# Cross-attention kernel: the order of the score-maximum products, and the shape of the tail keys' value product

## The chip, the cores and the metric

The kernel runs on one core of a Trainium2 chip. The metric is the device time of one execution in microseconds (us), as the median of several.

## The reference, cut to what matters

```python
x = x + xattn(layernorm(x), ctx, ctx, Wq, bq, Wk, bk, Wv, bv, Wo, bo)   # x: 1024 x 128, ctx: 6404 x 128
x = x + ffn_block(layernorm(x), ...)                                    # causal attention + 8-expert FFN

# xattn: 16 heads of 8 columns
qh, kh, vh = split(q @ Wq + bq), split(k @ Wk + bk), split(v @ Wv + bv)
attn = softmax(einsum('bhqd,bhkd->bhqk', qh, kh) / sqrt(8))             # 16 x 1024 x 6404
out = einsum('bhqk,bhkd->bqhd', attn, vh) @ Wo + bo
```

The change lies in the cross-attention of 1024 queries over 6404 keys, the first 1200 us of the kernel.

## The kernel before, in words

The 16 heads form 4 groups of 4, the queries 2 halves of 512; a half has 2 quarters of 256. One **pass** v (0 to 15) is one head group and one quarter; two passes make a unit. A pass takes the keys in 50 tiles of 128 and a tail of 4 keys. A **step** (v, kt) is, on TensorE, `score` (L1197, four products of 256 columns in two 64-row halves of the array, keys as weights), on ScalarE two exponentials of 128 x 512 (L704), and `values` of the tile before, kt-1 (L1221, four heads, each 32 columns wide in the array, two instructions each, accumulated in bank 7). The scores of a step use two of three banks (4 to 6), so those of step kt+1 wait until the first exponential of step kt is done; the values wait for the second exponential of their tile.

The exponential needs the maximum of each query over all keys first. So beside the steps of pass v the kernel computes the maxima of pass v+1. Such a **slot** (item "max", L1182) is two products of 512 columns in the same 64-row halves (260 columns in the last of the 13 key chunks: a narrow slot) into a pair of banks, and one VectorE reduction of 128 x 1024 (L999). There are 52 slots a pass, of which 4 are narrow. The bank pairs alternate (a third pair is used only at the start), so a slot waits until the slot two places back is reduced; function `fill` holds that wait, and, if the item two places back was "rows", one more for ScalarE's copy (`shift_rows`):

```python
def fill(n):
    back = 3 if n < USES0 else SLOTS
    if n >= back:
        pe.wait_ge(S["p1_free"], n - back + 1)
        if n - SLOTS < BASE1 and SLOTTED1[n - SLOTS][0] == "rows":
            pe.wait_ge(S["shift_rows"], SLOTTED1[n - SLOTS][1] + 1)
```

After the last slot of a pass come "parts" (VectorE, L884 to L890: the negated maxima in three bf16 parts), then "rows" (TensorE L1231 writes them as rows, ScalarE L745 and VectorE L1010 copy them under the queries). "rows" and "out" (the transposed output of a unit, L1241) use bank pairs as slots do.

At the boundary of two passes TensorE does the last `values`, "end" (L1405: the tail keys' values, one product 128 x 128 by 256 columns, which is two instructions), and "tail" (L1209, the tail keys' scores, in the full array); ScalarE copies the accumulator (L765) and takes the tail's exponential.

In pass 14 the "way" stages 0 to 5 do the output projection, two layernorms and the projections of the next block for the first half of the queries (transposes L1261 and L1277, projections L1269, L1284, L1285; VectorE's layernorm chain, L840 to L878). Stages 2 and 3 are VectorE's alone. In pass 15 there are no more slots of this kind; maxima of the next attention ("m0") take their place from step 8.

Every engine runs the same list ITEMS1, made by `order1`, in order. It places one slot in each step, between scores and values; two in the steps of narrow slots; "rows" three slots into the next pass's maxima. Six slots (LAG) are ahead of the first step.

In the first 117 us the keys are projected chunk by chunk ("kp" on TensorE L1306, "k" on ScalarE L718, "kl" on VectorE L991), stored to DRAM by SyncE's queue and loaded again in the rows that the slots read, beside the slots of pass 0. SyncE's queue works through chunk c's store, then the loading of chunk c-1, in that order; after chunk 11's store and chunk 10's loading it sends out the second half's queries, waits for them, loads two units of queries, stores chunk 12 and loads chunks 11 and 12. The second half's queries come from "ln", "nx", "xt", "q", "ql" of half 1, placed by `halves`.

Of the kernel before, what the change touches and what calls it, by code (L numbers as in the profile page):

```python
# [33 lines left out]
P = 128  # L34
# [7 lines left out]
HG = 4  # L42
NG = H // HG
QH = 512
NHALF = N // QH
UNITS = NG * NHALF
QB = QH // P
PAIRS = HG // 2
# [12 lines left out]
CHUNKS = -(-SK // CW)  # L61
# [7 lines left out]
SLOTS = 2  # L69
AHEAD = 2  # L70
QW = 256
QUARTERS = QH // QW
VB = QW // P
VUNITS = QUARTERS * UNITS
# [5 lines left out]
LAG = 6  # L80
# [3 lines left out]
cwidth = lambda c: min(CW, SK - c * CW)  # L84


def order1():

    key_pieces = lambda c: [("kp", c, 0), ("kp", c, 1), ("k", c)]
    items = [("ln", 0), ("nx", 0)] + key_pieces(0) + [("xt", 0), ("kl", 0)] + key_pieces(1) + [("q", 0), ("ql", 0)]
    items += [("kl", 1)] + key_pieces(2) + [("kl", 2)] + key_pieces(3) + [("kl", 3)]
    halves = {(5, 1): ("ln", 1), (6, 2): ("nx", 1), (6, 3): ("xt", 1), (7, 0): ("q", 1), (7, 2): ("ql", 1)}
    slot = lambda v, i, x: ("max", v, i, VB * (v % QUARTERS) + x // PAIRS, x % PAIRS)
    for c in range(CHUNKS):
        tiles = min(4, KT - 4 * c)
        for x in range(VB * PAIRS):
            items.append(slot(0, c, x))
            if c + 4 < CHUNKS:  # L100
                items += {0: key_pieces(c + 4), 2: [("kl", c + 4)]}.get(x, [])
            if x in (1, 2):
                items += [("vp", c, k) for k in range(tiles)][2 * x - 2:2 * x]
            if x == (2 if tiles > 2 else 1):
                items.append(("v", c))
            if (c, x) in halves:
                items.append(halves[c, x])
    items += [("parts", 0), ("vt", 0)]
    side = [(v, i, x) for v in range(1, VUNITS) for i in range(CHUNKS) for x in range(VB * PAIRS)]
    held = []  # L110

    def take(weight):

        got = []
        while side and weight > 0:
            v, i, x = side.pop(0)
            got.append(slot(v, i, x))
            weight -= 1 if i < CHUNKS - 1 else 0.5
            if (i, x) == (CHUNKS - 1, VB * PAIRS - 1):
                got.append(("parts", v))  # L120
                if v == VUNITS - 1:
                    held.append(("rows", v))
            if (i, x) == (0, 2):
                held.append(("rows", v - 1))
        return got

    items += take(3) + [held.pop()] + take(LAG - 3)
    for v in range(VUNITS):
        for kt in range(KT):
            items.append(("score", v, kt))  # L130
            items += take(1)
            if v == VUNITS - 1:
                items += EARLY_MAXIMA.get(kt, [])
            items += held
            held.clear()
            if kt or v:
                items.append(("values", v, kt - 1) if kt else ("values", v - 1, KT - 1))
            if v and kt == 0:
                items.append(("end", v - 1))
            if kt == 0:  # L140
                items.append(("tail", v))
            if v and v % QUARTERS == 0 and kt == 1:
                held.append(("out", v // QUARTERS - 1))
            if (v, kt) in WAY_AT:
                items.append(("way", WAY_AT.index((v, kt))))
    return items + [("values", VUNITS - 1, KT - 1), ("end", VUNITS - 1), ("out", LAST)]


WAY_PORTS = (0, 1, 4, 5, 6)
WAY_AT = tuple((VUNITS - 2, kt) for kt in (5, 8, 12, 18, 24, 27)) + ((VUNITS - 1, 6),)  # L150
EARLY_FROM = 8


# [190 lines left out]
def build(nc, A):  # L344
    ctx = ExitStack()
    with ctx:
# [7 lines left out]
        ps = ctx.enter_context(nc.psum_tensor("ps", [P, 8, 512], F32))  # L354
        ACC = 7
# [8 lines left out]
        def shared(*tensors):  # L364

            with ExitStack() as held:
# [5 lines left out]
        _, ctxT, K3 = shared(("KS0_below", [P, PAIRS, SK], F32R), ("ctxT", [P, SK], F32),  # L372
                             ("K3", [P, KRING, SPLIT, CW], F32R))
        assert SK + KRING * SPLIT * CW <= PAIRS * SK
        Q20, K20, Q21, _, K21 = shared(("Q20", [P, H // 2, QH], F32R), ("K20", [P, H // 2, QH], F32R),
                                       ("Q21", [P, H // 2, QH], F32R), ("between", [P, B1 - 3 * H * QH], BF16),
                                       ("K21", [P, H // 2, QH], F32R))
# [11 lines left out]
        V = Vf[:, 0:KT * H * VC].rearrange("p (t h c) -> p t h c", t=KT, h=H)  # L389
        V2 = V[:, 0:NB, :, :]  # L390
        VTAIL = sb("VTAIL", [P, NG, P])
# [4 lines left out]
        PTAIL = sb("PTAIL", [P, QH])  # L396
# [34 lines left out]
        rows = {n: sb("r_" + n, [P, D]) for n in ("bv", "bo", "l1w", "l1b", "l2w", "l2b", "bv2", "bo2")}  # L431
# [29 lines left out]
        S = {n: sem(n) for n in names}  # L461
# [24 lines left out]
        for k in POST_PORTS:  # L486
            n = BASE1 + USE2["post", k, 0]
            PORTS[0].append((2 * (n % 2), S["p1_ready"], n + 1, S["p1_free"], n + 1))
            c = len(PORTS[1]) + 1
# [668 lines left out]
        def _(pe):  # L1158
# [140 lines left out]
            for item in ITEMS1:  # L1299
                what, u = item[:2]  # L1300
# [101 lines left out]
                if what == "values":  # L1402
                    values(u, item[2])
                if what == "end":
                    pe.matmul(ps[:, ACC, 0:QW], VTAIL[:, u // QUARTERS // NHALF, :], PTAIL[:, 0:QW], start=False, stop=True,  # L1405
                              skip_group_check=True).then_inc(S["av_done"], 1)
                if what == "out":
                    if u == LAST:
                        pe.wait_ge(S["m0_free"], len(M0))
# [215 lines left out]
```

## Time and profile before

| | us |
|---|---|
| median of 3 runs | 1545.96 (1545.03 to 1553.95) |
| the profiled execution | 1548.34 |
| its span, first to last instruction | 1546.6 |
| TensorE busy | 1417.7 (92%) |
| VectorE busy | 1251.7 (81%) |
| ScalarE busy | 1053.3 (68%) |
| granted TensorE clock, mean | 0.934 |

The span is what the trace covers; busy is the union of an engine's instructions. Matmuls are pipelined and their ends modelled, so the starts are the better guide. PEld is TensorE's weight loads. An idle time in brackets names the instruction that ended it.

### The profile page before, as it was taken

The page shows a single profiled execution, that of the slowest core. Times are in us where ns is not written, and L with a number is a line of the kernel's source. Part 1 is how long each engine was busy: PE and PEld are TensorE (multiplying, and loading weights), DVE is VectorE, ACT ScalarE, POOL GpSimd, SP SyncE. Part 2 cuts the span into 40 slices and gives each one's busy share as a digit, 9 for nine tenths or more (in the row PEclk, how much of TensorE's full clock was granted, in tenths as well). Part 3 has the DMA queues.
Part 4 walks back from the last instruction along what each step waited for, and adds up shares of the span by engine and source line. Part 5 has one row for each costly group of instructions (what it writes and reads, how often), then busy time and mean ns, then how long its engine had stood idle before and what let it go on. Part 6 is the DMA issues. An engine that isn't in the chain of part 4 may idle for free.

```text
span 1546.6 us, 31566 instructions
## 1 busy us (share of the span) xinstructions
PE 1417.7 (92%) x13248; PEld 668.1 (43%) x13248; DVE 1251.7 (81%) x1519; ACT 1053.3 (68%) x1966; POOL 115.9 (7%) x144
## 2 busy tenths in 40 slices
PE   4679999999999999999999999997899787888999
PEld 2444444444444444444444444443444343433343
DVE  4889999999999999999999999998835558733433
ACT  1127888888888888888888888885677434553333
POOL 8005000000000000000000030000010310000000
PEclk7869999999999999999999999999899857877999
DMA  8644000001300000220000000000040050000000
GB/s 293 214 122 90 2 1 8 2 2 25 69 2 1 8 2 2 51 43 2 1 8 2 1 3 2 1 1 1 1 110 2 34 184 1 1 1 1 0 0 14
DMA packets 24883, 50.73 MB, mean 33 GB/s; under 512 B 3973, under 2 KB 8717, under 8 KB 24101
## 3 DMA queue, kind: packets, MB, share of 16 engines
q1 hardware_dynamic: 24036, 47.40, 10.7%
q8 instruction: 104, 1.70, 0.5%
q10 hardware_dynamic: 704, 1.31, 0.2%
q14 instruction: 39, 0.31, 0.1%
HBM read 28.77 MB, written 19.93 MB: 31 GB/s over the span
## 4 chain that ended last, share of the span: by engine, by line
PE 57%; DVE 35%; ACT 2%; issue 2%; DMA 2%; SPq 1%; POOL 0%; ACTq 0%; POOLq 0%; DVEq 0%
DVE PM L999 27%; PE ps L1221 17%; PE ps L1197 14%; PE ps L1182 8%; PE ps L1570 4%; PE ps L1539 3%; PE ps L1528 2%; PE ps L1515 2%; ACT PR L704 2%; PE ps L1487 1%; DVE PM L1127 1%; DMA qparts<-q 1%; PE ps L1405 1%; PE ps L1306 1%; PE ps L1251 1%
## 5 line engine op out<-in xcount | busy, mean ns | idle before, releaser
L704 ACT ACTIVATE PR<-ps 128x512 f32<-128x512 f32 (+2 forms) x1792 | 949.6, 584 | 256.3 <-PE ps L1197 178.0
L999 DVE TENSOR_REDUCE PM<-ps 128x2 f32<-128x1024 f32 (+1 forms) x832 | 973.3, 1184 | 55.5 <-PE ps L1182 40.1
L1221 PE MATMUL ps<-PR,Vf 128*32 128x256 f32 x6400 | 518.6, 394 | 0.6 <-ACT PR L704 0.6
L1197 PE MATMUL ps<-QU,KS 64*128 64x256 f32 x3200 | 407.1, 332 | 4.3 <-ACT PR L704 1.8
L1197 PEld LDWEIGHTS ps<-QU,KS 64*128 64x128 f32 x3200 | 241.0, 186 | 342.9 <-ACT PR L704 324.0
L1182 PE MATMUL ps<-KS,QU 64*128 64x512 f32 (+1 forms) x1664 | 335.7, 405 | 36.1 <-DVE PM L999 23.8
L1221 PEld LDWEIGHTS ps<-PR,Vf 128*32 128x32 f32 x6400 | 129.5, 108 | 188.1 <-ACT PR L704 162.0
L1182 PEld LDWEIGHTS ps<-KS,QU 64*128 64x128 f32 x1664 | 159.9, 190 | 57.9 <-DVE PM L999 36.5
L815 ACT ACTIVATE PR<-ps,b1c 128x512 f32<-128x512 f32 x64 | 43.9, 687 | 87.8 <-PE ps L1539 87.8
L1127 DVE TENSOR_REDUCE PM<-ps 128x2 f32<-128x1024 f32 (+3 forms) x64 | 63.5, 1022 | 27.2 <-PE ps L1487 14.5
L1147 DVE TENSOR_TENSOR PR<-PR,ps 128x512 f32<-128x512 f32 x64 | 42.8, 685 | 51.5 <-ACT PR L815 51.2
L1515 PE MATMUL ps<-Q,K 64*128 64x512 f32 (+3 forms) x192 | 65.3, 517 | 18.3 <-ACT PR L704 17.4
L1570 PE MATMUL ps<-PR,flat 128*128 128x512 f32 x128 | 66.9, 607 | 6.1 <-DVE PR L1147 6.0
L1539 PE MATMUL ps<-XT,flat 128*128 128x512 f32 x128 | 69.1, 626 | 0.0
L661 POOL MEMSET QU<- 3x1024 f32 x10 | 9.5, 946 | 632.8 <-PE ps L1405 632.5
L1515 PEld LDWEIGHTS ps<-Q,K 64*128 64x128 f32 x192 | 32.2, 242 | 55.7 <-ACT PR L704 44.3
L1528 PE MATMUL ps<-PR,Vf 128*32 128x512 f32 (+3 forms) x384 | 53.8, 644 | 2.1 <-POOL PR L690 1.9
L900 DVE RECIPROCAL RD<-ps 128x16 f32<-128x16 f32 x16 | 4.0, 252 | 55.9 <-PE ps L1241 55.9
L1487 PE MATMUL ps<-K,Q 64*128 64x512 f32 (+3 forms) x128 | 37.7, 529 | 5.1 <-DMA Q<-q2parts 4.2
L1570 PEld LDWEIGHTS ps<-PR,flat 128*128 128x128 f32 x128 | 23.6, 191 | 40.1 <-issue 23.8
L718 ACT ACTIVATE K<-ps,cols 128x512 fp32r<-128x512 f32 (+1 forms) x13 | 8.6, 671 | 47.4 <-PE ps L1306 39.9
L667 POOL MEMSET Q<- 32x1024 f32 x16 | 14.5, 946 | 334.9 <-DMA k2parts<-flat 205.1
(163 smaller groups left out, 645.7 us busy)
## 6 DMA issues: line engine op xcount, KB each, us to landing
kparts<-K SPq DMA_DIRECT2D x24, 512.0 KB, 4.3
KS<-kparts SPq DMA_DIRECT2D x6, 1601.0 KB, 14.8
ctxT<-in_ctxT SPq DMA_DIRECT2D x12, 256.0 KB, 5.4
KS<-kparts SPq DMA_DIRECT2D x24, 128.0 KB, 3.9
q2parts<-flat SPq DMA_DIRECT2D x4, 512.0 KB, 3.3
k2parts<-flat SPq DMA_DIRECT2D x4, 512.0 KB, 5.4
Q<-q2parts SPq DMA_DIRECT2D x4, 512.0 KB, 8.0
K<-k2parts SPq DMA_DIRECT2D x4, 512.0 KB, 8.4
```

The costliest lines, as they stand in the source:

```text
L704: act.activation(dst, src, ACT.Exp).then_inc(S["exp_done"], 1)
L815: act.activation(PRf[:, (m % 4) * QH:(m % 4 + 1) * QH], ps[:, m % 4, :], ACT.Gelu, bias=b1c[:, e * FC + c:e * FC + c + 1]).then_inc(S["h_g ...
L999: dve.tensor_reduce(PM[:, 2 * t:2 * t + 2, qb, i], ps[:, bank:bank + 2, 0:cwidth(i)], AX.X, ALU.max)\
L1127: dve.tensor_reduce(PM2[:, 2 * pair:2 * pair + 2, qb, c], ps[:, bank:bank + 2, 0:w], AX.X, ALU.max)\
L1182: x = pe.matmul(ps[:, use_bank(n) + r, 0:cwidth(i)], QU[row, u % 3, t, qb * P:(qb + 1) * P], keys[u // NHALF % 2][row, t, i * CW:i * CW + ...
L1197: i = pe.matmul(ps[:, score_bank(n + r), t * QW:(t + 1) * QW], keys[u // NHALF % 2][row, t, kt * P:(kt + 1) * P], QU[row, u % 3, t, quarte ...
L1221: i = pe.matmul(ps[32 * h:32 * h + 32, ACC, 0:QW], Vf[:, v0:v0 + 32], PRq[:, (KT * v + kt) % QSTEP, h % 2, h // 2, :], start=(kt == 0), st ...
L1487: i = pe.matmul(ps[:, bank + r, 0:w], q2s[half][row, PAIRS * g + t, qb * P:(qb + 1) * P], k2s[c][row, PAIRS * g + t, 0:w], start=True, sto ...
L1515: pe.matmul(ps[:, score_bank(n), c0:QH], k2s[kt // QB][row, PAIRS * g + t, k0:k0 + P], q2s[half][row, PAIRS * g + t, c0:QH], start=True, s ...
L1528: i = pe.matmul(ps[32 * h:32 * h + 32, ACC, c0:QH], Vf[:, v0:v0 + 32], PR[:, a % STEP, h, c0:QH], start=(x == 0), stop=(x == kts2(half) - ...
L1539: pe.matmul(ps[:, m % 4, :], fc1[:, e, c * P:(c + 1) * P], XT[:, half * QH:(half + 1) * QH], start=True, stop=True).then_inc(S["h_psum"], 1)
L1570: i = pe.matmul(ps[:, 6 + half, :], fc2[:, e, c, :], PRf[:, (4 + m % 4) * QH:(5 + m % 4) * QH], start=False, stop=(e == E - 1 and c == FC ...
```

## The change

`order1` places slots by a model of the three engines' times, not one a step. A step may hold a slot after its scores if the pair of banks is free within 0.1 us of the model's TensorE time, and another after its values if the pair is free. "rows", "out" and the "way" stages are placed by the same bookkeeping. "out" comes after the values, from step 2 on and once a pair is free. The key pieces of chunk c+4 move from behind slot x=0 to behind x=2, and "kl" from behind x=2 to behind x=0 of the next chunk; the second half's "nx", "xt", "q" move one to two slots. `WAY_AT` is (5, 8, 11, 16, 21, 24) in place of (5, 8, 12, 18, 24, 27).

"end" becomes four products, one for each head, 32 weight columns wide, in the tile positions of `values`.

The order that results, for passes 4, 13 and 14 (one word a step; | is the values, m a slot, n a narrow slot, P parts, R rows, O out, E end, T tail, W a way stage; what stands ahead of | is between scores and values):

```
before, pass 4:  m|ET m| mO| m| ... m| nn| nnP| m| m| mR| m| m| m|
after, pass 4:   m|ETm m| m| m| m| m| m|O m|m |m |m |m |m m| m| m| m| m|m |m |m |m |m m| m| m| m| m|m |m |m |n |n n| nP|m m| | m| R| m|m |m |m m| m| m| m| m|m |m |m |m |m |m
after, pass 13:  m|ETm m| m| m| m| m| m|n |n n|nP m|m | | m| R|m m| m| m| m| m| m|m |m |m |m |m m| m| ...
before, pass 14: m|ET m| mO| m| m| m|W0 m| m| m|W1 m| m| m| m|W2 ... m| nn| nnPR| | | | | | |
after, pass 14:  |ETm m| m| m| n| n|OW0 n|nP R| |W1 | | |W2 | | | | |W3 | | | | |W4 | | |W5 | | ... |
```

```diff
-    halves = {(5, 1): ("ln", 1), (6, 2): ("nx", 1), (6, 3): ("xt", 1), (7, 0): ("q", 1), (7, 2): ("ql", 1)}
+    halves = {(5, 1): ("ln", 1), (6, 3): ("nx", 1), (7, 0): ("xt", 1), (7, 1): ("q", 1), (7, 2): ("ql", 1)}
...
-            if c + 4 < CHUNKS:
-                items += {0: key_pieces(c + 4), 2: [("kl", c + 4)]}.get(x, [])
+            if x == 0 and 4 <= c + 3 < CHUNKS:
+                items.append(("kl", c + 3))
...
+            if x == 2 and c + 4 < CHUNKS:
+                items += key_pieces(c + 4)
...
+    SWITCH, SCORES, VALUES, EXP, OVER, BACK = 0.183, 0.224, 0.56, 0.494, 0.2, 0.65
+    pe, act, dve, mode = 0.0, 0.0, 0.0, ""
+    free, banks = [0.0] * SLOTS, [0.0] * 3
+
+    def use(item):
+        nonlocal pe, dve, mode
+        pe = max(pe, free[0]) + (SWITCH if mode != "P" else 0.0)
+        mode = "P"
+        if item[0] == "max":
+            columns = cwidth(item[2])
+            pe += columns / 2400
+            dve = max(dve, pe + OVER) + 0.076 + 2 * columns / 960
+        else:
+            pe, mode = pe + (0.2 if item[0] == "rows" else 0.45), ""
+            dve = max(dve, pe + OVER) + 0.65
+        free.append(dve + 0.14)
+        free.pop(0)
+        items.append(item)
...
+    def fits(slack):
+        return side and free[0] <= pe + slack
...
         for kt in range(KT):
+            pe = max(pe + (SWITCH if mode != "P" else 0.0), banks[1]) + SCORES
+            mode = "P"
             items.append(("score", v, kt))
-            items += take(1)
+            for _ in range(2):
+                act = max(act, pe + OVER) + EXP
+                banks.append(act + 0.16)
+                banks.pop(0)
+            if fits(SLACK):
+                take()
...
             if kt or v:
+                pe += VALUES + (0.055 if mode == "P" else 0.0)
+                mode = "V"
                 items.append(("values", v, kt - 1) if kt else ("values", v - 1, KT - 1))
...
+            if outs and kt >= outs[0][0] and free[0] <= pe:
+                use(outs.pop(0)[1])
...
+            if fits(0.0) and side[0][0] == "max":
+                take()
...
-WAY_AT = tuple((VUNITS - 2, kt) for kt in (5, 8, 12, 18, 24, 27)) + ((VUNITS - 1, 6),)
+WAY_AT = tuple((VUNITS - 2, kt) for kt in (5, 8, 11, 16, 21, 24)) + ((VUNITS - 1, 6),)
...
                 if what == "end":
-                    pe.matmul(ps[:, ACC, 0:QW], VTAIL[:, u // QUARTERS // NHALF, :], PTAIL[:, 0:QW], start=False, stop=True,
-                              skip_group_check=True).then_inc(S["av_done"], 1)
+                    for h in range(HG):
+                        i = pe.matmul(ps[32 * h:32 * h + 32, ACC, 0:QW], VTAIL[:, u // QUARTERS // NHALF, 32 * h:32 * h + 32],
+                                      PTAIL[:, 0:QW], start=False, stop=True, skip_group_check=True, tile_position=(0, 32 * h))
+                    i.then_inc(S["av_done"], 1)
```

## Rows read from the trace of the kernel before

**Rows 1.** The page, chain that ended last: shares of the span by engine.

```profile
PE 57%; DVE 35%; ACT 2%; issue 2%; DMA 2%; SPq 1%; POOL 0%; ACTq 0%; POOLq 0%; DVEq 0%
```

**Rows 2.** Timeline, a step with a slot: start us, us, engine line op tiles, count, idle before.

```profile
520.55 0.64 PE L1221 MATMUL ps<-PR,Vf 128*32 128x256 f32 x8
...
521.13 0.50 PE L1197 MATMUL ps<-QU,KS 64*128 64x256 f32 x4
521.36 0.19 PEld L1182 LDWEIGHTS ps<-KS,QU 64*128 64x128 f32 x2
521.48 0.40 PE L1182 MATMUL ps<-KS,QU 64*128 64x512 f32 x2
...
521.80 0.42 PE L1221 MATMUL ps<-PR,Vf 128*32 128x256 f32 x4
```

**Rows 3.** Timeline, a step without a slot, end of pass 14.

```profile
1128.17 0.30 PEld L1197 LDWEIGHTS ps<-QU,KS 64*128 64x128 f32 x4 [0.60 <-ACT PR L704]
...
1128.66 0.64 PE L1221 MATMUL ps<-PR,Vf 128*32 128x256 f32 x8
1128.77 1.09 ACT L704 ACTIVATE PR<-ps 128x512 f32<-128x512 f32 x2 [0.16 <-PE ps L1197]
1129.42 0.19 PEld L1197 LDWEIGHTS ps<-QU,KS 64*128 64x128 f32 x2 [0.60 <-ACT PR L704]
```

**Rows 4.** Timeline of ScalarE, pass 5: steps with narrow slots, with slots, with rows.

```profile
501.67 1.09 ACT L704 ACTIVATE PR<-ps 128x512 f32<-128x512 f32 x2 [0.16 <-PE ps L1197]
503.37 1.09 ACT L704 ACTIVATE PR<-ps 128x512 f32<-128x512 f32 x2 [0.61 <-PE ps L1197]
...
507.11 1.09 ACT L704 ACTIVATE PR<-ps 128x512 f32<-128x512 f32 x2 [0.16 <-PE ps L1197]
509.07 0.59 ACT L745 ACTIVATE QU<-ps 3x512 fp32r<-3x512 f32 x1 [0.87 <-PE ps L1231]
509.98 1.09 ACT L704 ACTIVATE PR<-ps 128x512 f32<-128x512 f32 x2 [0.33 <-PE ps L1197]
511.27 1.09 ACT L704 ACTIVATE PR<-ps 128x512 f32<-128x512 f32 x2 [0.20 <-PE ps L1197]
```

**Rows 5.** Timeline of ScalarE: first exponentials of pass 0, pass 14 (and its step 1), pass 15.

```profile
117.16 1.08 ACT L704 ACTIVATE PR<-ps 128x512 f32<-128x512 f32 x2 [3.19 <-PE ps L1197]
...
1041.52 1.08 ACT L704 ACTIVATE PR<-ps 128x512 f32<-128x512 f32 x2 [0.23 <-PE ps L1197]
...
1043.65 1.09 ACT L704 ACTIVATE PR<-ps 128x512 f32<-128x512 f32 x2
...
1131.33 1.09 ACT L704 ACTIVATE PR<-ps 128x512 f32<-128x512 f32 x2 [0.22 <-PE ps L1197]
```

**Rows 6.** Timeline, pass 14: two queued slots on VectorE, and two waits of TensorE.

```profile
1068.58 2.36 DVE L999 TENSOR_REDUCE PM<-ps 128x2 f32<-128x1024 f32 x2
...
1069.86 0.80 PE L1182 MATMUL ps<-KS,QU 64*128 64x512 f32 x2 [4.76 <-DVE PM L999]
...
1120.55 0.27 PE L1231 MATMUL ps<-identb,C 128*3 128x128 bf16 x2 [2.63 <-DVE C L886]
```

**Rows 7.** Windows: stretch, length, busy (count) by engine, granted clock, DMA.

```profile
1069.90:1080.00 10.10, 10.06 (x84) 4.29 (x84) 7.73 (x17) 5.43 (x10) 0.00 (x0) 0.73 0.00 0
```

**Rows 8.** Timeline of TensorE, pass 14: way stages 1 and 5, and the scores behind.

```profile
1055.06 1.16 PE L1269 MATMUL ps<-wq,XT 128*128 128x128 f32 x8
...
1095.30 1.12 PE L1284 MATMUL ps<-XT,wqkv 128*128 128x512 f32 x2
...
1097.22 0.51 PE L1197 MATMUL ps<-QU,KS 64*128 64x256 f32 x4
```

**Rows 9.** Chain that ended last, first 120 us: start us, us, what.

```profile
81.89 0.67 DVE K L991
...
86.42 5.76 DMA qparts<-q
...
98.96 1.22 PE ps L1182 x4
```

More of the change, by code:

```diff
@@ L108, in order1 @@
     items += [("parts", 0), ("vt", 0)]
[L109 to L125, printed above, removed]
@@ L127, in order1 @@
-    items += take(3) + [held.pop()] + take(LAG - 3)
+    side = []
+    for v in range(1, VUNITS):
+        side += [slot(v, i, x) for i in range(CHUNKS) for x in range(VB * PAIRS)]
+        side.insert(len(side) - CHUNKS * VB * PAIRS + 3, ("rows", v - 1))
+        side.append(("parts", v))
+    side.append(("rows", VUNITS - 1))
+    SWITCH, SCORES, VALUES, EXP, OVER, BACK = 0.183, 0.224, 0.56, 0.494, 0.2, 0.65
+    pe, act, dve, mode = 0.0, 0.0, 0.0, ""
+    free, banks = [0.0] * SLOTS, [0.0] * 3
@@ L128, in order1, with parts, take @@
+    def parts():
+        nonlocal dve
+        while side and side[0][0] == "parts":
+            dve += 1.4
+            items.append(side.pop(0))
+    def fits(slack):
+        return side and free[0] <= pe + slack
+    def take():
+        use(side.pop(0))
+        parts()
+    for _ in range(LAG):
+        take()
+    outs = []
     for v in range(VUNITS):
+        while ("rows", v) in side:
+            take()
         for kt in range(KT):
+            pe = max(pe + (SWITCH if mode != "P" else 0.0), banks[1]) + SCORES
+            mode = "P"
@@ L130, in order1 @@
             items.append(("score", v, kt))
-            items += take(1)
+            for _ in range(2):
[3 more added lines that the diff above has]
+            if fits(SLACK):
+                take()
             if v == VUNITS - 1:
                 items += EARLY_MAXIMA.get(kt, [])
-            items += held
-            held.clear()
             if kt or v:
+                pe += VALUES + (0.055 if mode == "P" else 0.0)
+                mode = "V"
@@ L137, in order1 @@
                 items.append(("values", v, kt - 1) if kt else ("values", v - 1, KT - 1))
-            if v and kt == 0:
-                items.append(("end", v - 1))
             if kt == 0:
+                if v:
+                    items.append(("end", v - 1))
                 items.append(("tail", v))
-            if v and v % QUARTERS == 0 and kt == 1:
-                held.append(("out", v // QUARTERS - 1))
-            if (v, kt) in WAY_AT:
-                items.append(("way", WAY_AT.index((v, kt))))
+                pe, act, mode = pe + 0.9, act + 0.56, ""
@@ new lines, in order1 @@
+                if v and v % QUARTERS == 0:
+                    outs.append((2, ("out", v // QUARTERS - 1)))
+            if outs and kt >= outs[0][0] and free[0] <= pe:
+                use(outs.pop(0)[1])
+            if (v, kt) in WAY_AT:
+                k = WAY_AT.index((v, kt))
+                if k in WAY_PORTS:
+                    use(("way", k))
+                else:
+                    items.append(("way", k))
+                dve += (0.0, 1.6, 5.1, 5.1, 0.0, 1.7, 1.4)[k]
+            if fits(0.0) and side[0][0] == "max":
+                take()
@@ L146, in order1 @@
+    assert not side and not outs
     return items + [("values", VUNITS - 1, KT - 1), ("end", VUNITS - 1), ("out", LAST)]
+SLACK = 0.1
 WAY_PORTS = (0, 1, 4, 5, 6)
-WAY_AT = tuple((VUNITS - 2, kt) for kt in (5, 8, 12, 18, 24, 27)) + ((VUNITS - 1, 6),)
+WAY_AT = tuple((VUNITS - 2, kt) for kt in (5, 8, 11, 16, 21, 24)) + ((VUNITS - 1, 6),)
 EARLY_FROM = 8
```

## The prediction

> **What bounds the kernel now.** I read the page's chain first, then single steps in the timeline, then ScalarE's timeline, whose exponentials mark every step. The chain lies mostly on TensorE, a third on VectorE [rows 1], so the question is which of the two holds a step. A pass is 50 steps; a step is the scores of key tile kt, one Max slot, the values of kt-1. In a step with a slot TensorE goes scores 521.13, slot 521.48, values 521.80 (previous values 520.55): 0.345 + 0.325 + 0.58 = 1.25 us [rows 2]. In a step with no slot the pitch is the same, 1128.17 to 1129.42 [rows 3]: there the scores wait 0.60 us for ScalarE. The loop is exponential (0.60 us) done, scores of the next tile in the bank that it frees, next exponential. Three undisturbed steps, 503.37 to 507.11, give 1.247 each [rows 4]. So two limits coincide: taking the slot out of a step gives nothing back, and a second slot in a step is paid in full. VectorE, which takes 1.13 us a slot when slots are queued (2.36 - 1.23, first of [rows 6]), is the limit only in places: at the end of a pass, and where long VectorE work stands between two slots.
>
> Where the passes lose: passes 0 to 13 run from 117.16 to 1041.52 [rows 5], 924.4 us for 700 steps; 700 x 1.247 is 872.9. The 51 us above it are, per pass: the step with two narrow slots (503.37 - 501.67 = 1.70, 0.45 over), the step with the maxima's rows (509.98 - 507.11 = 2.87, 1.62 over, and 0.04 in the next) [rows 4], the pass boundary (1043.65 - 1041.52 = 2.13, 0.88 over) [rows 5], the output step in every second pass, and some cold steps at the start. Pass 14 takes 1131.33 - 1041.52 = 89.8 us [rows 5], 27 over its 62.4: its slots stand behind the layernorm work of the "way" stages, once for 4.76 us, once again 14 us later, and the rows of pass 15 wait 2.63 us for the parts of the maxima [rows 6]. After the first such stall the clock falls from 2.4 towards 1.2 GHz: 0.73 of full speed over ten us, so a part at either level [rows 7].
>
> **The change part by part.** I took the new order from its code, item by item. In the first 700 steps: 323 have one early slot (between scores and values), 240 one late slot (after the values), 69 two wide slots, 17 two of which at least one is narrow; 9 boundary steps have two, 9 rows steps a late one, and the other 33 none, rows alone or a boundary with one. All slots end at step 6 of pass 14 rather than step 43.
>
> (a) A late slot costs what an early one does, 0.22 us of TensorE, if it shares the shape with the scores behind it: after a slot of 0.213 us of columns the next instruction follows. But the values are now right behind the scores and wait for the second exponential, 0.49 us after the scores [rows 3]. With pitch T they start at 1.735 - T after the scores (1.247 + 0.49 = 1.735), and then need 0.58 + 0.22: T = 1.268, or 0.02 over the old step. 240 x 0.02 = +4.9 us (0 to +10).
> (b) A two-slot step: 0.345 + 0.325 + 0.58 + 0.22 = 1.47, 0.22 over. No row shows it undisturbed; it lies between 0.1 (if the loop hides half) and 0.33 (the full cost of an early slot [rows 2]); I take 0.22, the column time of a slot. 69 x 0.22 = +15.4; the 17 with narrow slots +1.1; the 9 boundary steps +2.0.
> (c) The pairs of narrow slots go: 14 x 0.45 = -6.3.
> (d) Rows: now 1.66 over per pass, 23.2 in all. That time is a wait for VectorE to free the slot two places back, behind the parts. The new order has a step or two without slots ahead. Then a rows step costs ScalarE's copy (0.59 [rows 4], 0.24 above its slack). But in 9 passes the pattern is rows, late slot, then early slot in the next step: the second slot takes the bank of the rows and waits for `shift_rows`. ScalarE copies only after both exponentials, done some 2.2 us after the scores, where TensorE wants the slot at 1.76; the delay shifts that step's values: 0.63 for the pair. 9 x 0.63 + 5 x 0.24 = 6.9, so -16.3 us (-20 to -10).
> (e) Output after the values, not between: -0.18 x 6 = -1.1.
> (f) The tail keys' values. Before, two instructions 128 columns wide follow the values with a change of shape, then the tail's scores in the same shape. After, eight narrow ones continue the shape of the values (0.24 us a batch), and the change of shape comes ahead of the tail's scores. The count of changes stays; 1.07 for 0.92 us: +0.15 a pass, +2.1 in 14 (-0.7 to +3). ScalarE's copy starts some 0.15 earlier, which nobody waits for.
> Passes 0 to 13 together: 4.9 + 15.4 + 1.1 + 2.0 - 6.3 - 16.3 - 1.1 + 2.1 = +1.8 us. They get no shorter, but hold the slots of 37 further steps.
>
> (g) Pass 14. 62.4 for its steps; boundary +1.0; output +0.6; `WAY_AT` 0 directly behind the output, where TensorE waits for VectorE's normalisation and bias (about 1.3) and transposes 0.6: +1.9; rows of pass 15 right behind the parts: VectorE still has the copy, two narrow slots and the parts (1.35) ahead: +1.9; W1 +0.95 (1.09 of work [rows 8], less 0.15 that the loop hides), W4 +0.45, W5 1097.22 - 1095.30 = 1.92 [rows 8], +1.75 net; 0.7 for cold steps after the two waits. In all 71.7 against 89.8: -18.1 us (-22 to -13). No slot stands behind the layernorms any more; late next are the loop and these projections. The earlier W2, W3 and W5 only bring data for pass 15 sooner.
>
> (h) The start. Until 60 us VectorE is the limit and the same work stays. Then the second half's layernorm chain moves one or two slots back, and "kl" of chunk 11 from behind slot (7,2) to behind (8,0). SyncE's queue stores it, then sends the queries out, waits 5.76 us for them, and only then stages chunk 11: today 81.89 to 98.96 [rows 9]. All of that queue moves with "kl" 11: I get 85.5 for it, 3.5 later (two slots 2.3, the query chain inside, less a key projection that no longer delays slot (7,1)). The 1.3 us that VectorE already idles there say that the delay goes through. +3.5 us (0 to +5).
>
> (i) Pass 15: +0.15.
>
> Sum: 1.8 - 18.1 + 3.5 + 0.15 = -12.7 us. The profiled execution (1548.34, span 1546.6) is 2.4 above the median of 1545.96; it would come to 1535.6, the median to 1533.3.
>
> **The Trainium skill on two of these.** In the step the weights of the slot start to load at 521.36, while the score matmuls of the same rows run until 521.63 [rows 2]. The Trainium skill, "TensorE: Matmul & The Clock Gate", Part 3, The mechanism, says that a weight load overlaps matmuls in flight only when the row group differs. By that rule a late slot would expose one more load, as in rival C; the row speaks against it. The other, "TensorEngine Tiling (Array Packing)", Key Properties: a change of tiling mode drains the array. By the rule alone (f) would be exactly nothing, for the number of changes is equal; by the rows it is +2.
>
> **Rivals.** B: a second slot is cheaper than its columns. For it: the scores' weight loads sit idle 0.60 us in a step without a slot [rows 3], and the 0.58 of the values may hold slack. Then (a) is 0 and (b) 5: 15 us less, 1518. Against: the matmuls themselves leave no gap.
> C: the late slot pays a change of shape and the scores behind it pay their own, 0.325 + 0.345 where I have 0.22 + 0.34: 0.105 for each of some 340 late slots, +36 us: 1569, slower. Break-even is 0.04 a slot, 1% slower begins at 0.09. Against it: both are 64-row tiles, and scores to slot, early, costs only 0.12 after the last batch.
> D: the change doesn't do what it says in its model: steps longer than planned leave slots unready or rows waiting as now, or each chunk's keys arrive late at the start (they are staged two slots later, with some 3 us to spare). Rows kept at half their cost, +5, and a start +3 worse: 1541.
>
> **How the numbers follow.** Forecast 0.61 (own range 1526 to 1540), B 0.14, C 0.09, D 0.16. The range 1520 to 1546 takes in forecast and D and part of B. About 1% (15.5 us) is what a measurement of this kernel tells from no change. The forecast lies just inside: a third of it is beyond 1%, so faster 0.34; slower is C, 0.08; same 0.58.
>
> **What would show it.** In the profile after: first pass exponential near 120.6 (h); passes 0 to 13 at 66.2 us each; steps with a late slot 1.27, with two slots 1.47; rows steps under 2 us; boundary 2.3 to 2.5; pass 14 near 72 with no wait on a reduction over 2 us and about 44 steps of 1.25 without a slot. It is wrong if empty steps fall below 1.2 us, since then moving slots forward would be a gain in itself, or if late slots cost over 0.26.

## The result, and the profile after

| | us |
|---|---|
| the changed kernel, median of 9 runs | 1532.45 (1528.54 to 1546.27) |
| the kernel before, 9 runs on the same chip | 1546.14 (1542.56 to 1553.95) |
| ratio | 0.9922, 95% interval 0.9898 to 0.9945 |
| profiled execution of the changed kernel | 1531.04, span 1529.3, granted clock 0.946 |

The change gives 0.8%, 13.7 us between the medians; 1533.3 was forecast. The first page line is the busy time by engine, the second the chain, which answers to [rows 1]:

```profile
PE 1411.1 (92%) x13344; PEld 690.0 (45%) x13344; DVE 1217.1 (80%) x1519; ACT 1053.3 (69%) x1966; POOL 115.3 (8%) x144
...
PE 81%; DVE 8%; ACT 6%; DMA 2%; issue 2%; SPq 1%; POOL 0%; ACTq 0%; POOLq 0%; DVEq 0%
```

VectorE's share of the chain falls from 35% to 8%, and yet the kernel gains 0.8%. A share of the chain says who released whom, not what a release cost: a step with an early slot takes 1.255 us in the mean before and 1.26 after, whoever stands in the chain, and a step without a slot 1.247.

Where the time went is read from ScalarE's first exponentials, as in [rows 5]. Timeline of ScalarE after the change: starts of pass 0, pass 14 and its step 1, pass 15 (start us, us, engine, line, operation, idle before).

```profile
117.40 1.08 ACT L755 ACTIVATE PR<-ps 128x512 f32<-128x512 f32 x2 [1.80 <-PE ps L1248]
...
1048.26 1.08 ACT L755 ACTIVATE PR<-ps 128x512 f32<-128x512 f32 x2 [0.23 <-PE ps L1248]
...
1050.40 1.08 ACT L755 ACTIVATE PR<-ps 128x512 f32<-128x512 f32 x2 [0.28 <-PE ps L1248]
...
1119.06 1.09 ACT L755 ACTIVATE PR<-ps 128x512 f32<-128x512 f32 x2 [0.22 <-PE ps L1248]
```

Read in the same way in every profile (e1 to e11 are the experiments below; pass 15 ends with the start of the second exponential of its last step):

| us | until pass 0 | passes 0-13 | pass 14 | pass 15 | rest | span |
|---|---|---|---|---|---|---|
| before | 117.2 | 924.4 | 89.8 | 68.8 | 346.5 | 1546.6 |
| after | 117.4 | 930.9 | 70.8 | 68.8 | 341.5 | 1529.3 |
| e10, the change again | 119.0 | 931.2 | 70.9 | 68.8 | 349.9 | 1539.7 |
| e1, four products | 119.9 | 924.8 | 90.3 | 68.8 | 351.8 | 1555.6 |
| e2, the order | 119.8 | 930.9 | 70.9 | 68.8 | 344.5 | 1534.9 |
| e3, late slots | 117.8 | 944.1 | 90.0 | 68.8 | 343.2 | 1563.9 |
| e4, double and empty | 121.6 | 956.3 | 89.8 | 68.8 | 343.7 | 1580.1 |
| e8, the same, late between | 126.2 | 938.1 | 89.4 | 68.8 | 344.7 | 1567.3 |
| e5, slots behind rows apart | 119.9 | 928.0 | 72.4 | 68.8 | 340.9 | 1530.0 |
| e6, the old start | 126.0 | 931.3 | 72.4 | 68.8 | 340.9 | 1539.4 |
| e7, another order | 117.1 | 913.6 | 71.7 | 77.4 | 337.3 | 1517.1 |
| e9, e7 with rows apart | 119.1 | 917.7 | 72.4 | 77.0 | 342.2 | 1528.3 |
| e11, e7 with the split early | 119.4 | 913.6 | 72.5 | 68.8 | 341.5 | 1515.9 |

Two columns move by themselves. The same kernel (after, e10) has 341.5 and 349.9 us behind pass 15, and the kernels whose start is that of before (before, e1, e3, e4, e8) reach pass 0 anywhere from 117 to 126 us. Both go with the granted clock. From 30 to 60 us it was 0.50, which is 1.2 GHz throughout, in e6 and e8 (126.0 and 126.2 us), 0.72 in e4 (121.6) and 0.81 to 0.98 in the others (117.1 to 119.9). Behind pass 15 it was 0.81 in e1 and e10 (351.8 and 349.9) and 0.83 to 0.85 in the others (337.3 to 346.5). The middle columns repeat within 0.4 us for kernels of one order, except pass 14 (70.8 to 72.4 for one order). So the change is +6.5 us in passes 0 to 13 and -19.0 in pass 14, -12.5 us in all; the 5 us that the shorter rest seems to give in this profile aren't shown to be its work.

The steps after the change. Timeline of ScalarE in pass 6: an early slot (536.24), two slots (537.49), five late slots (538.95 to 544.02, three of them shown), the step back to an early slot (545.27 to 546.61).

```profile
536.24 1.08 ACT L755 ACTIVATE PR<-ps 128x512 f32<-128x512 f32 x2 [0.16 <-PE ps L1248]
537.49 1.08 ACT L755 ACTIVATE PR<-ps 128x512 f32<-128x512 f32 x2 [0.17 <-PE ps L1248]
538.95 1.09 ACT L755 ACTIVATE PR<-ps 128x512 f32<-128x512 f32 x2 [0.38 <-PE ps L1248]
540.19 1.09 ACT L755 ACTIVATE PR<-ps 128x512 f32<-128x512 f32 x2 [0.16 <-PE ps L1248]
541.49 1.09 ACT L755 ACTIVATE PR<-ps 128x512 f32<-128x512 f32 x2 [0.21 <-PE ps L1248]
...
545.27 1.09 ACT L755 ACTIVATE PR<-ps 128x512 f32<-128x512 f32 x2 [0.15 <-PE ps L1248]
546.61 0.60 ACT L755 ACTIVATE PR<-ps 128x512 f32<-128x512 f32 x1 [0.26 <-PE ps L1248]
```

The steps take 1.25, 1.46, 1.24, 1.30 us, and 1.34 for the one that goes back. Over the 700 steps, the time above 1.247 a step, in us, by kind (a step behind rows counts there; so 64 of 69 two-slot steps stand in their own row):

| | before | after |
|---|---|---|
| boundary | 12.4 (x14) | 14.4 (x14) |
| rows, with the step behind | 23.2 (x14) | 10.9 (x14) |
| two wide slots | | 14.7 (x64) |
| late slot | | 6.9 (x227) |
| first early slot after late ones | | 3.6 (x50) |
| early slot | 4.9 (x624) | 3.1 (x241) |
| narrow slots | 6.4 (x28) | 0.9 (x47) |
| output | 4.7 (x6) | 3.4 (x6) |

The 23 steps that hold no slot at all take 1.247 us each: leaving a slot out gives nothing back, and the prediction's sign of being wrong, an empty step under 1.2, did not come. The five two-slot steps that stand right behind a rows step without a slot take only 1.25 us, since ScalarE's copy had left TensorE time to spare there. So a second slot is paid in full only where both limits coincide.

In the first early slot after late ones the slot waits for VectorE. In the step at 545.27 its weights start to load at 545.02, 0.05 us after the reduction of the slot two places back has ended (544.97); in the median of the other early steps 0.2 us lie between.

Timeline of the two-slot step and the late slot behind it, TensorE's matmuls and weight loads (PEld):

```profile
537.56 0.64 PE L1272 MATMUL ps<-PR,Vf 128*32 128x256 f32 x8
538.12 0.19 PEld L1233 LDWEIGHTS ps<-KS,QU 64*128 64x128 f32 x2 [0.41 <-DVE PM L1050]
538.13 0.50 PE L1233 MATMUL ps<-KS,QU 64*128 64x512 f32 x2
538.23 0.42 PEld L1248 LDWEIGHTS ps<-QU,KS 64*128 64x128 f32 x4
538.46 0.40 PE L1248 MATMUL ps<-QU,KS 64*128 64x256 f32 x4
538.79 0.16 PEld L1272 LDWEIGHTS ps<-PR,Vf 128*32 128x32 f32 x8
538.79 0.64 PE L1272 MATMUL ps<-PR,Vf 128*32 128x256 f32 x8
```

Values, slot, scores, values follow with no gap. Rival C turns on the load between slot and scores. The scores' weights start to load at 538.23, 0.10 us after the slot's two matmuls of 512 columns started in the same rows (538.13; their modelled ends are at 538.63). The Trainium skill, "TensorE: Matmul & The Clock Gate", Part 3, The mechanism, ties such an overlap to a different row group; by that rule each late slot would wait for a load. Here both 64-row halves are running and are loaded at once, as in [rows 2], and the late slots cost 0.03 us.

The step with rows. Timeline of ScalarE, and then TensorE's slot that waits for it:

```profile
558.09 1.09 ACT L755 ACTIVATE PR<-ps 128x512 f32<-128x512 f32 x2 [0.15 <-PE ps L1248]
559.20 0.59 ACT L796 ACTIVATE QU<-ps 3x512 fp32r<-3x512 f32 x1
559.82 1.08 ACT L755 ACTIVATE PR<-ps 128x512 f32<-128x512 f32 x2
561.53 1.09 ACT L755 ACTIVATE PR<-ps 128x512 f32<-128x512 f32 x2 [0.62 <-PE ps L1248]
```

```profile
558.68 0.50 PE L1233 MATMUL ps<-KS,QU 64*128 64x512 f32 x2
559.02 0.40 PE L1248 MATMUL ps<-QU,KS 64*128 64x256 f32 x4
559.94 0.49 PE L1233 MATMUL ps<-KS,QU 64*128 64x512 f32 x2 [0.52 <-ACT QU L796]
560.36 0.64 PE L1272 MATMUL ps<-PR,Vf 128*32 128x256 f32 x8
```

The copy stands between the exponentials with no idle time before or after: this step is ScalarE's, 1.72 us. Then the next slot has waited 0.52 us for the copy (559.94), and its step takes 1.71: a wait on a buffer, as forecast, in a size that wasn't. Before, TensorE waited for VectorE in such a step, 0.39 us ahead of the slot and 0.72 ahead of the rows; those waits are gone (timeline of before, the step from 507.11 in [rows 4]):

```profile
507.41 0.50 PE L1182 MATMUL ps<-KS,QU 64*128 64x512 f32 x2 [0.39 <-DVE PM L999]
...
508.63 0.22 PE L1231 MATMUL ps<-identb,C 128*3 128x128 bf16 x2 [0.72 <-DVE PM L999]
```

Pass 14 after the change, the waits that remain (timeline of TensorE):

```profile
1058.22 0.63 PE L1312 MATMUL ps<-ident,OX 128*128 128x128 f32 x4 [1.56 <-DVE OX L929]
...
1062.43 0.22 PE L1282 MATMUL ps<-identb,C 128*3 128x128 bf16 x2 [1.91 <-DVE C L937]
```

The 4.76 us wait for a reduction [rows 6] has no counterpart; the two steps that stood behind layernorms before took 7.29 and 6.74 us, and now every step from 9 to 20 takes 1.24. TensorE waits 1.56 us for the normalised output and 1.91 for the parts, early in the pass. The granted clock there, where it was 0.73 before [rows 7] (windows: us, busy by engine, clock, DMA):

```profile
1056.00:1066.00 10.00, 6.53 (x80) 4.05 (x76) 6.47 (x16) 4.53 (x10) 0.00 (x0) 1.00 0.01 2
1066.00:1076.00 10.00, 9.03 (x104) 3.65 (x96) 8.76 (x52) 8.74 (x17) 0.00 (x0) 1.00 0.00 1
```

The start: chain that ended last in the changed kernel, against [rows 9] (start us, us, what).

```profile
83.44 0.67 DVE K L1042
...
87.98 5.70 DMA qparts<-q
...
100.59 1.22 PE ps L1233 x4
```

Chunk 11's first slot comes 1.6 us later (98.96 to 100.59), but the first exponential only 0.24. From that slot to the first exponential it is 18.20 us before and 16.81 after: one slot fewer stands ahead of the first scores.

### The profile page after: what moved, and what is told of

It reads as the page before. It is cut to its first block, busy times and chain, and to the rows that moved or that the text cites. A ratio compares the mean times of both kernels' runs of the same rounds, so it can differ in the third digit from the quotient of the medians.

```text
span 1529.3 us, 31755 instructions
## 1 busy us (share of the span) xinstructions
PE 1411.1 (92%) x13344; PEld 690.0 (45%) x13344; DVE 1217.1 (80%) x1519; ACT 1053.3 (69%) x1966; POOL 115.3 (8%) x144
## 3 DMA queue, kind: packets, MB, share of 16 engines
q8 instruction: 105, 1.72, 0.5%
q10 hardware_dynamic: 704, 1.31, 0.2%
## 4 chain that ended last, share of the span: by engine, by line
PE 81%; DVE 8%; ACT 6%; DMA 2%; issue 2%; SPq 1%; POOL 0%; ACTq 0%; POOLq 0%; DVEq 0%
PE ps L1272 26%; PE ps L1248 19%; PE ps L1233 17%; ACT PR L755 5%; PE ps L1623 3%; PE ps L1592 3%; DVE PM L1050 3%; PE ps L1581 3%; PE ps L1568 2%; DVE PM L1178 1%; PE ps L1540 1%; DMA qparts<-q 1%; PE ps L1292 1%; DMA Q<-q2parts 1%; PE ps L1302 1%
## 5 line engine op out<-in xcount | busy, mean ns | idle before, releaser
L1050 DVE TENSOR_REDUCE PM<-ps 128x2 f32<-128x1024 f32 (+1 forms) x832 | 939.3, 1181 | 44.1 <-PE ps L1233 35.0
L1233 PE MATMUL ps<-KS,QU 64*128 64x512 f32 (+1 forms) x1664 | 374.5, 449 | 30.4 <-DMA QU<-qparts 10.7
L1248 PE MATMUL ps<-QU,KS 64*128 64x256 f32 x3200 | 370.3, 309 | 12.5 <-ACT PR L755 4.7
L1248 PEld LDWEIGHTS ps<-QU,KS 64*128 64x128 f32 x3200 | 251.9, 185 | 218.1 <-ACT PR L755 202.2
L1568 PE MATMUL ps<-Q,K 64*128 64x512 f32 (+3 forms) x192 | 65.2, 518 | 19.8 <-ACT PR L755 19.5
L718 POOL MEMSET Q<- 32x1024 f32 x16 | 14.4, 946 | 299.3 <-DMA k2parts<-flat 167.7
L781 ACT ACTIVATE Vf<-ps 128x512 f32<-128x512 f32 (+1 forms) x13 | 7.5, 579 | 42.8 <-PE ps L1380 42.8
```

Source lines behind the costliest of these rows:

```text
L1050: dve.tensor_reduce(PM[:, 2 * t:2 * t + 2, qb, i], ps[:, bank:bank + 2, 0:cwidth(i)], AX.X, ALU.max)\
L1233: x = pe.matmul(ps[:, use_bank(n) + r, 0:cwidth(i)], QU[row, u % 3, t, qb * P:(qb + 1) * P], keys[u // NHALF % 2][row, t, i * CW:i * CW + ...
L1248: i = pe.matmul(ps[:, score_bank(n + r), t * QW:(t + 1) * QW], keys[u // NHALF % 2][row, t, kt * P:(kt + 1) * P], QU[row, u % 3, t, quarte ...
L1568: pe.matmul(ps[:, score_bank(n), c0:QH], k2s[kt // QB][row, PAIRS * g + t, k0:k0 + P], q2s[half][row, PAIRS * g + t, c0:QH], start=True, s ...
```

## The experiments

Ratios are to the kernel before, run beside each, with 95% intervals; e1 to e11 are shortened names of the labels.

**e1 and e2: the two parts apart.** e1 is the kernel before with the four products of "end" and nothing else of the change, e2 the change with the one product in their place.

> The kernel before with one edit, the tail keys' values as four products. Theory of the forecast: one batch more in the values' shape, +0.15 us a pass boundary, +2.3 us in all, boundary step 2.28. What the trace of after suggests (its boundary step with one slot takes 2.14, before it was 2.13): nothing, +0.1 us in all, boundary step 2.13 to 2.14. Rival, that a change of tile shape is saved: -0.18 a boundary, step 1.95, -3 us.

Measured: 1544.82 us, ratio 0.999 (0.9964 to 1.0016). The 13 boundaries with one early slot take 2.12 to 2.14 us before and 2.12 to 2.15 in e1: nothing, not +0.15 each.

> The changed kernel with the tail keys' values as one block product again: the new order alone. If the four products do nothing, it equals the changed kernel within 1 us: about 1531 to 1533, 13 to 15 us under before, boundary steps of 2.37 and 2.14 as there. If the four products carry part of the gain, it is 3 us or more above the changed kernel. Its stretch behind the last exponential of pass 15, which the change doesn't touch, tells whether the 5 us that the changed kernel's profile is shorter there (341.5 against 346.5) belong to the change (then again 341 to 342) or to the clock of one execution (then anything from 339 to 347).

Measured: 1536.87 us, ratio 0.9942 (0.9916 to 0.9968); passes 0 to 13 930.9 and pass 14 70.9, as in the changed kernel. The order is the whole effect that the profiles show.

**e3: all slots late.** The slots of steps 1 to 39 of passes 0 to 13 stand behind the values, in the kernel before (cut):

```diff
-            items += take(1)
+            got = take(1)
+            late = 1 <= kt < 40 and v < 14
+            items += [] if late else got
...
+            if late:
+                items += got + held
```

> The kernel before, but in steps 1 to 39 of passes 0 to 13 the one slot stands behind the values, not between scores and values: 546 late slots. Theory of the forecast: steps alternate between 1.25 and 1.29, mean 1.268, +0.02 each, +11 us in all, plus about 1 us for the changes between early and late; 1558. Rival C (change of shape on both sides of a late slot): 0.105 each, +57 us, 1603. Rival, that only the place and not the wait counts: +0.

Measured: 1565.31 us, ratio 1.0149 (1.0097 to 1.0201). 540 steps with a late slot at 1.274 us, +0.027 each (six more stand in output steps). Passes 0 to 13 rise by 19.8 us rather than 11 to 12: the rest is in the pairs of narrow slots behind late ones (2.13 to 2.15 us for 1.70) and in the change back to early (1.31 to 1.36), steps in which VectorE is still behind. Rival C would have made it 57.

**e4 and e8: what a two-slot step costs.** Both make four double steps a pass and leave a slot out three steps later. In e8, whose edit this is (cut), the slots between are late:

```diff
-            items += take(1)
+            phase = (kt - 6) % 8 if v < 14 and 6 <= kt < 34 else 9
+            items += [] if phase in (1, 2, 3) else take(1)
...
+            if phase in (0, 1, 2):
+                items += take(1)
```

> The kernel before, but four times in each of passes 0 to 13 a step has two slots and the third step behind it none: 56 pairs, the count of slots ahead the same. Theory of the forecast: the step with two takes 1.47, the empty one 1.247 like any other, so +0.22 a pair, +12.5 us, 1558.5. Rival, the placing model's view: an empty step is shorter (1.02 to 1.08) and pays for the double, so +0.05 a pair or less, 1546 to 1549.

Measured: 1580.9 us, ratio 1.0219 (1.0189 to 1.025): passes 0 to 13 +31.9 where 12.5 was expected. The double step is 1.47 and the empty one 1.25, as stated, but the step behind the double takes 1.59. Timeline of e4: ScalarE from the double step on, then TensorE's slot behind it.

```profile
404.60 1.09 ACT L707 ACTIVATE PR<-ps 128x512 f32<-128x512 f32 x2 [0.16 <-PE ps L1200]
406.07 1.09 ACT L707 ACTIVATE PR<-ps 128x512 f32<-128x512 f32 x2 [0.38 <-PE ps L1200]
407.66 1.08 ACT L707 ACTIVATE PR<-ps 128x512 f32<-128x512 f32 x2 [0.50 <-PE ps L1200]
408.91 1.09 ACT L707 ACTIVATE PR<-ps 128x512 f32<-128x512 f32 x2 [0.17 <-PE ps L1200]
```

```profile
406.07 0.18 PEld L1185 LDWEIGHTS ps<-KS,QU 64*128 64x128 f32 x2 [0.30 <-DVE PM L1002]
```

The third slot waits for VectorE's reduction of the slot two places back; the values stand behind it. e8, run later, asks whether that wait is the cause:

> As the run with 56 doubles, each followed by an empty step (33 us over before, as the step right behind a double took 1.60), but the two steps behind the double have their slot late, then the empty one. Theory: the 0.35 is the third slot's wait for the pair of banks that VectorE still reads, since it follows the second by 0.57 us; with the late place it follows by a full step and waits for nothing: double 1.47, the step behind it 1.25, +0.25 in all per double, +14 us over before. Rival, that a double costs 0.57 whatever follows, as VectorE must make the time good: +33 us again.

```profile
403.56 1.08 ACT L707 ACTIVATE PR<-ps 128x512 f32<-128x512 f32 x2 [0.16 <-PE ps L1200]
405.03 1.09 ACT L707 ACTIVATE PR<-ps 128x512 f32<-128x512 f32 x2 [0.38 <-PE ps L1200]
406.28 1.08 ACT L707 ACTIVATE PR<-ps 128x512 f32<-128x512 f32 x2 [0.16 <-PE ps L1200]
```

Measured: 1565.15 us, ratio 1.0111 (1.0071 to 1.0152); passes 0 to 13 +13.7 (expected 14). The double costs 1.47, and the late slot behind it 1.25 (timeline above, the same place). So the wait of the third slot is the cause of the 0.35 us, and the late slots of the changed kernel are the price at which its doubles don't wait.

**e5 and e6: the rows, and the start.** e5 moves each of the two slots behind "rows" one place on, e6 restores the places of before in the first 117 us. The edit of e5 (cut):

```diff
+        if kinds == ["rows", "values", "max", "score", "max", "values"]:
+            _, a, m1, b, m2, c = items[n:n + 6]
+            items[n + 1:n + 6] = [a, b, m1, c, m2]
```

> The changed kernel; in the 9 passes where rows is followed by a late slot and that by an early one (1.72 and 1.71 us for the two steps) the late slot moves behind the next scores and the early one behind the next values, so the rows step has no slot and the next has two. Theory (the second slot waits for ScalarE's copy of the rows, which runs behind both exponentials and delays the next by 0.47): 1.72 and 1.25 as in the 5 passes that have this already, -0.46 each, -4 us in all. Rival, that VectorE's backlog sets these steps: the wait moves one step on, within 1 us of the changed kernel.

Measured: 1531.57 us, ratio 0.992 (0.9883 to 0.9956). Rows 1.72, the step behind 1.25 rather than 1.71, the next 1.34, as there an early slot follows a late one again; passes 0 to 13 are 2.9 us shorter than after the change, where 4 was expected. The medians can't tell the two kernels apart; the steps do.

> The changed kernel with the key pieces and the second half's steps of the first 117 us in their places before the change. The forecast had the new places at +3.5 us, so -3.5 here. The trace of the changed kernel has chunk 11's first slot 1.6 us later than before (100.59 against 98.96), so -1.6 at that point, and chunk 11's low parts at 81.9. The first exponential (117.2 to 121.6 in five profiles so far, by the clock in the cold stretch before it) won't tell it.

Measured: 1532.78 us, ratio 0.9908 (0.9872 to 0.9945), as the changed kernel within the intervals. The passes are the same. Chunk 11's first slot was expected 1.6 us earlier and came 8.6 us later (109.18), the first exponential at 125.99: the clock of 0.50 hides what the edit did, and the expectation is neither borne out nor refuted. From the slot to the exponential it is 16.81 us, as after the change, so those 1.4 us belong to the order and not to the places in the start.

**e7, e9 and e11: an order from the measured prices.** e7 pays for few doubles and keeps most slots early: 11 wide two-slot steps in passes 0 to 13 in place of 69, 177 late slots in place of 227, rows six steps behind the parts. The 36 slots that are left run beside pass 14, where the steps of `SKIP`, beside its VectorE work, have none. `order1` is written anew and `WAY_AT` is (6, 9, 12, 19, 25, 28); of the edit, the constants:

```diff
+ROWS_AFTER = 6
+DOUBLES = [(v, 12) for v in range(11)]
+SKIP = (4, 10, 15, 16, 17, 22, 23, 24, 30)
```

> An order of its own from the step prices: slots one a step and early; the four narrow ones two a step in two steps; 11 doubles in all instead of 69, each followed by late slots and no early one; after parts late slots until rows, seven steps on, with no early slot behind them; no empty steps in passes 0 to 13; in pass 14 slots left out where VectorE has its layernorm chains, and rows of pass 15 seven steps behind its parts. Starts and the tail product as in the changed kernel. By the measured prices passes 0 to 13: 872.9 + boundaries 11.4 + rows 14 x 0.47 + outputs 3.5 + doubles 2.4 + late steps 4.5 + changes late to early 2.2 + cold and other 4.8 = 908 (930.9 in the changed kernel); pass 14 about 70 (70.8). 23 us under the changed kernel, 1509. Rival, that VectorE (some 60 of 65 us a pass) is so near its limit that slots wait without the empty steps: passes stay at 66 and the whole within 5 us of the changed kernel.

Measured: 1520.68 us, ratio 0.9862 (0.9823 to 0.9901), the interval just touching that of the changed kernel. Passes 0 to 13 take 913.6 us, 17.3 less than after the change, pass 14 71.7 though 36 slots run beside it; but pass 15, whose own order is unchanged, takes 77.4. The time is 12 us above the expected 1509: pass 15 is 8.6 us and passes 0 to 13 are 5.6 us over. Its slots behind rows still waited (1.99 us a rows step). e9 takes those apart, and it also puts the way stages 1 to 5 earlier, on the theory that a late stage holds pass 15:

> The own order with two corrections from its trace. Rows: no slot in its step (1.72), two in the next (1.25), one early in the next but one (1.34), in place of rows with a late slot behind late slots (1.99 and the change back to early): -3.6 us in passes 0 to 13, 910. The way stages of pass 14 earlier, at steps 6, 8, 9, 10, 20, 23 and the slots left out behind them in one stretch, so that the next attention's rows are stored and loaded before step 8 of pass 15, which waited 7 us: pass 14 about 70, pass 15 68.8 in place of 77.4. 14 us under the first own order, 25 under the changed kernel: 1507. Rival, that the wait in pass 15 has another cause than the late way stage: pass 15 stays at 77, 1517.

Measured: 1530.05 us, ratio 0.9913 (0.9882 to 0.9944). This missed the expected 1507 by 23 us. The rows steps are as expected, 1.72 and 1.25, but twelve steps take 1.89 where early slots begin again and VectorE is behind, passes 0 to 13 are 4 us longer than in e7 and not 3.6 shorter, and pass 15 stays at 77.0: the late way stages weren't the cause. What holds pass 15 is in e7's timeline: VectorE's rows copy and the subtraction that makes the low parts of the next attention's queries and keys, SyncE's stores and loads of them, and TensorE's first product with them.

```profile
1099.73 0.70 DVE L1026 CAST QU<-ps 3x512 fp32r<-3x512 f32 x1 [4.82 <-PE ps L1247]
1100.46 1.29 DVE L971 TENSOR_TENSOR flat<-flat 128x512 fp32r<-128x512 f32 x2
```

```profile
1101.25 0.91 SPq L540 DMA_DIRECT2D q2parts<-flat  x2
1102.20 2.20 SPq L540 DMA_DIRECT2D k2parts<-flat  x2
1106.26 1.35 SPq L540 DMA_DIRECT2D Q<-q2parts  x2
1110.13 0.80 SPq L540 DMA_DIRECT2D K<-k2parts  x2
```

```profile
1119.30 0.48 PE L1397 MATMUL ps<-K,Q 64*128 64x128 f32 x2 [5.45 <-issue]
```

The subtraction was ready to run since way stage 5, whose casts start at 1076.63, but stands on VectorE's queue behind "rows" of pass 15, which e7 puts near the end of pass 14; 18 us of stores and loads hang on it. e11 is e7 with that one step moved ahead (the whole edit):

```diff
-                yield
+                if half:
+                    yield
                 for t, f, parts in (("q2", fq, qparts2), ("k2", fk, kparts2)):
                     dve.wait_ge(S[t + "_h"], half + 1)
                     dve.tensor_tensor(parts[:, 1, :], f, parts[:, 0, :].bitcast(F32), ALU.subtract).then_inc(S[t + "_l"], 1)
+                if half == 0:
+                    yield
```

> The order of e7_own_order, with one thing moved: for the first half of the next attention, VectorE's two subtractions that make the low part of its queries and keys run right behind the casts of way stage 5, no longer at the head of stage 6. In e7_own_order they start at 1100.46 us, behind the rows copy of pass 15 (1099.73), the stores are issued at 1101.25 and the loads at 1106.26 and 1110.13, and TensorE's first product of the next attention starts at 1119.30, after 5.45 us without work. The theory: this queue on VectorE, and the 18 us of stores and loads behind it, are the whole of the wait. Then the stores start some 25 us earlier, the step of the first product takes about 1.4 us in place of 8.35, pass 15 is 68.8 us again in place of 77.4, passes 0 to 13 stay at 913.6 (+-2), and the time is about 1512 (1508 to 1516), a ratio of about 0.979 to the kernel before. The rival: the wait belongs to the free pair of banks, or to what else the first product of the next attention waits for; then pass 15 stays at 77 us, though the stores are early, and the time at 1520.

Timeline of e11, SyncE's queue, and TensorE at the first product:

```profile
1080.52 0.91 SPq L540 DMA_DIRECT2D q2parts<-flat  x2
...
1089.22 0.80 SPq L540 DMA_DIRECT2D K<-k2parts  x2
```

```profile
1116.83 0.22 PE L1400 MATMUL ps<-K,Q 64*128 64x128 f32 x2
```

Measured: 1518.51 us, ratio 0.9815 (0.977 to 0.9861). The stores start 20.7 us earlier, nothing waits, the step takes 1.42 us instead of 8.35 and pass 15 68.79. That settles the cause of the 8.6 us in pass 15. The time is 6 us above the expected 1512, outside the range given: in its profile the start is 2.3 and the rest 4.2 us longer than in e7's, the two columns that move by themselves, and pass 14 0.8. It is the fastest of the kernels here, though its interval and e7's overlap.

**e10: the changed kernel once more,** for the spread of the columns.

> The changed kernel itself, beside the own order on one chip. Passes 0 to 13 at 931, pass 14 at 71 (72.4 where the clock falls after the waits at its start), pass 15 at 68.8; what lies before the first exponential and behind the last one of pass 15 by the clock: 117 to 126 and 338 to 352 as in the profiles so far.

Measured: 1535.19 us, ratio 0.9927 (0.9891 to 0.9963); the row in the table.

## Why the prediction held, and where its steps missed

The mechanism was the forecast one: no gain in the passes, and the stalls of pass 14 removed. That the time came out within 1 us (1532.45 for 1533.3) is luck. Passes 0 to 13 cost 6.5 us where 1.8 was forecast, and the start shows 0.24 where 3.5 was forecast; the two misses cancel, and the clock of a profile moves the start and the rest by more than either.

- **(a)** +0.03 for a late slot, not +0.02 (6.9 against 4.9 us), and a cost that had no term: when early slots begin again after late ones, VectorE has not yet freed the pair, 0.07 us for each of 50 such steps, 3.6 us.
- **(b)** Two wide slots 1.46 to 1.47: right. That this holds only with a late or no early slot behind it (e4, e8) the prediction didn't see. In the changed kernel late slots follow its doubles, so it pays for this only through (a).
- **(c), (e)** Right to 1 us.
- **(d)** The term that missed most. The gain was there, 12.3 us and not 16.3, and its cause too: before, TensorE waited 0.39 and 0.72 us for VectorE in a rows step. But the new rows step was costed with 0.35 us of slack on ScalarE in which the copy's 0.59 would hide. A step of the loop leaves ScalarE idle for only 0.16 us [rows 4], the copy takes that up, and the step grows by 0.47. The slot behind waits 0.52 us more for the same copy. 0.93 a pair instead of 0.63, 0.47 instead of 0.24 alone. e5 takes the second half away and finds 2.9 us.
- **(f)** Nothing instead of +2.1 (e1: the boundary stays 2.13). The row-based estimate counted columns. The Trainium skill, "TensorEngine Tiling (Array Packing)", Key Properties, lets a change of mode drain the array; by it alone, with the number of changes equal, (f) was to be zero, and the boundaries agree, though no run separates the drains from the columns.
- **(g)** -19.0 against -18.1: right. The two steps with waits took 3.90 and 3.16 us where 3.75 and 3.15 were forecast. The clock stayed at 1.00 there. In e6, with the same order of pass 14, the rows step took 4.07 us, the clock was 0.72 behind it (1072 to 1077) and the pass 72.4, so the miss is no more than its spread. No run moves `WAY_AT` alone; what it gives beside the slots is read from the trace and not shown.
- **(h)** Mis-sized: +0.24 us to the first exponential in the profile instead of +3.5. The second half's "nx", "xt" and "q" move by one slot each, not by one to two. Chunk 11 came only 1.6 us later, and one slot fewer ahead of the first scores gives 1.4 of it back, for which the prediction had no term. Neither sign is shown: the seven profiles with the new start reach pass 0 at 117.1 to 119.9 us, the six with the old one at 117.2 to 126.2, and the lowest clocks are all among the old. Whether the new places keep the clock up or the profiles happened to fall so stays open.
- **(i)** Nothing.

Rival C is refuted by e3. B fell with the 1.46 us of the doubles; only behind a rows step is a second slot free. D's part came true in small: rows kept 4 us more than forecast.

## What to carry to other kernels

Where two limits of a loop coincide, moving work out of a step returns nothing, and putting it into another is paid in full. Price an order by step kinds measured in one trace, and each with its neighbours, since a slot's wait shows one step later. Spend the freedom only where a stall is seen: e11, with 11 doubles in place of 69, is faster than the changed kernel (ratios 0.9815 and 0.9922, intervals apart). When a step is moved later, list what stands behind it on every queue: a copy of 0.70 us held back 18 us of transfers.

## What the runs showed of the hardware

- ScalarE: two exponentials of 128 x 512 show 1.09 us together and 0.59 alone, so they start about 0.5 apart. The copy of the rows (3 x 512) between two of them adds 0.62 (559.20 to 559.82): it overlaps neither. This isn't so for every copy. The accumulator's (128 x 256) takes 0.38, and the tail's exponential starts 0.30 behind it (timeline of before, below). What sets the two apart no run here shows.
- TensorE: a weight load starts 0.10 us after matmuls of 512 columns on the same 64 rows have started (538.23 against 538.13), for the scores behind a slot. A slot's load behind scores starts at 521.36, beside score matmuls that started from 521.13 on [rows 2].
- The stretches outside the loop go with the granted clock: 117.1 us to the first exponential in e7, with 0.94 from 30 to 60 us, and 126.0 in e6 with 0.50. In the loop, where it is 1.00 (550 to 560 us), the same kind of step repeats within 0.01 us between profiles (a double: 1.47 in e4 and in e8).

```profile
1042.93 0.38 ACT L765 ACTIVATE OA<-ps 128x256 f32<-128x256 f32 x1 [0.32 <-PE ps L1405]
1043.23 0.39 ACT L704 ACTIVATE PTAIL<-ps 128x256 f32<-128x256 f32 x1
```
